# Graph attention on one core: the edge walk in one packed row of 1608 slots, eight at a time, instead of 849 steps of two slots

### What does this kernel compute?

```python
q = (x @ Wq.T + bq).reshape(N, 32, 8) * 32 ** -0.5
k = (x @ Wk.T + bk).reshape(N, 32, 8)
v = (x @ Wv.T + bv).reshape(N, 32, 8)
s = einsum('edh,edh->eh', q[src], k[dst])
m = segment_max(s, src)
e = exp(s - m[src])
z = segment_sum(e, src)
out = segment_sum((e / z[src])[:, None, :] * v[dst], src)
y = layernorm(x + out.reshape(N, 256) @ Wo.T + bo)
```

### What does the change do?

The slots that are in use, 40 or fewer of each tile, are laid one tile behind the other in one row (`picks`, `masks`), padded to 1608 slots, and walked in 201 batches of eight, whatever tile a slot belongs to. Scores of a batch are reduced, masked and turned to maxima by two scans with limits that reset at a tile's first slot. The rows of k and v lose the column of ones (the weight itself is written to that place of `pv`). The sum of a tile stays in one of eight PSUM banks over its slots: it is rescaled there once a batch, and ScalarE copies it out at each slot boundary, to the tile's place in `acc` where the tile changes and to a spare place where it does not. The bank of the next tile is zeroed by a matmul with zeros at each slot. q is loaded once a tile. Tile numbers are read from a table at each slot by VectorE, TensorE and ScalarE. Around the round, `keep_round` and `merge_round` save and merge sums of earlier rounds through DRAM; in the first round they do one entry each (of `merge_round` only the head is shown: a load of the entry, nine instructions of VectorE and one of ScalarE).

```diff
-KVW = D + VW
+KVW = 2 * D
+KVS = 520
...
+ACCS = TAB + 1
 B = 8
-STEPS = C // G + (E // P + (TILES - 1) * (G - 1)) // G
-LOOPS = (STEPS - 2) // B
-assert B % 2 == 0 and B % U == 0
+RING = 3
+ACT_SLOTS = 1
+QT = 4
+BANK = 512
+NS = -(-(C + E // P + 1) // B) * B
+BATCHES = NS // B
+LOOPS = BATCHES // (2 * RING)
+PIECE = NS // 4
+SW = HEADS * (B + 1)
...
-                    act.activation(kv_st[:, j, 0:D], kv_ps[j % 2][:, 0:D], ACT.Copy)
-                    act.activation(kv_st[:, j, D:KVW].rearrange("p (g w) -> p g w", w=HD + 1)[:, :, 0:HD],
-                                   kv_ps[j % 2][:, D:2 * D].rearrange("p (g w) -> p g w", w=HD), ACT.Copy)
+                    act.activation(kv_st[:, j, 0:KVW], kv_ps[j % 2][:, 0:KVW], ACT.Copy)
...
+def after(eng, signal, value):
+    if not isinstance(value, int) or value > 0:
+        eng.wait_ge(signal, value)
...
+        with nc.Fori(0, (gmax + (C - 1)) // C) as r:
+            some = ((r + 8191) >> 13) * (ACCS - 1) + 1
+            keep_round(nc, sem, some, kept, ones, acc, runmax)
             one_round(nc, sem, kv_rows, edge_keys, q_perm, ident, ones, upper, node_id, start_f, tile_deg,
-                      acc, runmax, cols, mask, step_tab, round_base)
-        finish(nc, sem, out, x_perm, ident, bias_parts, ones_b, wo_sb, node_id, acc)
+                      acc, runmax, round_base)
+            merge_round(nc, sem, some, kept, acc, runmax)
+        finish(nc, sem, out, x_perm, ident, bias_parts, ones_b, wo_sb, node_id, acc[:, VW:])
...
+def cleared(nc, used):
+    with nc.Block() as block:
+        @block.gpsimd
+        def _(pool):
+            numbers = range(used[0].num, used[-1].num + 1)
+            assert len(numbers) == len(used)
+            pool.dma_reset(numbers)
+            pool.sem_clear(numbers)
+def keep_round(nc, new_sem, some, kept, ones, acc, runmax):
+    used = [new_sem("kept_out"), new_sem("kept_clear")]
+    kept_out, kept_clear = used
+    with nc.Block() as block:
+        @block.sync
+        def _(sp):
+            with sp.Fori(0, some) as i:
+                tile = bounded(sp, i, ACCS - 1)
+                sp.dma_start(kept[bass.ds(tile * P, P), 0:VW], acc[:, bass.ds(tile * VW, VW)]).then_inc(kept_out, 16)
+                sp.dma_start(kept[bass.ds(tile * P, P), VW:], runmax[:, bass.ds(tile * HEADS, HEADS)]).then_inc(kept_out, 16)
+                sp.wait_ge(kept_out, i * 32 + 32)
+        @block.vector
+        def _(dve):
+            with dve.Fori(0, some) as i:
+                tile = bounded(dve, i, ACCS - 1)
+                dve.wait_ge(kept_out, i * 32 + 32)
+                dve.tensor_scalar(acc[:, bass.ds(tile * VW, VW)], ones[:, 0:1].to_broadcast([P, VW]), 0.0, None, ALU.mult)
+                dve.tensor_scalar(runmax[:, bass.ds(tile * HEADS, HEADS)], ones[:, 0:HEADS], M0, None, ALU.mult).then_inc(kept_clear, 1)
+                dve.wait_ge(kept_clear, i + 1)
+    cleared(nc, used)
...
+def merge_round(nc, new_sem, some, kept, acc, runmax):
...
+        picks = sb("picks", [P, NS + C], I16)
+        masks = sb("masks", [P, NS + C], BF16)
+        resets = sb("resets", [P, NS], BF16)
+        tab = sb("tab", [1, NS + 2], I32)
+        idx = sb("idx", [P, 2 * RING * B], I32)
+        kv = sb("kv", [P, RING * B, KVW])
+        q = sb("q", [P, QT * D])
+        pv = sb("pv", [P, 2, B + 1, VW])
+        s = sb("s", [P, 2, SW])
+        prefix, segmax, lims = sb("prefix", [P, SW]), sb("segmax", [P, RING, SW]), sb("lims", [P, 2, SW + 1])
+        zero_b = sb("zero_b", [32, VW], BF16)
...
+                    dve.scalar_tensor_tensor(part, outside, float(OUTSIDE), part, ALU.mult, ALU.add).then_inc(combined, 1)
+                    dve.wait_ge(combined, r + 1)
+                dve.wait_ge(packed, TILES)
+                did(dve.tensor_scalar(masks[:, :], picks[:, :], float(OUTSIDE), NEG, ALU.is_ge, ALU.mult))
+                settle()
+                did(dve.tensor_scalar(picks[:, :], picks[:, :], COL_MASK, None, ALU.bitwise_and))
+                dve.wait_ge(tab_ready, 1)
                 settle()
                 dve.tensor_scalar(round_base[:, :], round_base[:, :], float(C), None, ALU.add).then_inc(runs_ready, 1)
...
+                def look_up(kk, b, c):
+                    v = dve.value_load(tab[0:1, bass.ds(at_slot(kk, b, c), 1)], min_val=0, max_val=ACCS * P - 1)
+                    dve.reg_mov(tile_r[c % 2], v & (P - 1))
+                def prod(kk, b, c):
+                    j = (b % RING) * B + c
+                    tile = bounded(dve, tile_r[c % 2], TILES)
+                    dve.wait_ge(kv_in[j], turn(kk, b) * 16 + 16)
+                    dve.wait_ge(q_in, tile * 16 + 16)
+                    dve.tensor_tensor(kv[:, j, 0:D], kv[:, j, 0:D], q[:, bass.ds((tile & (QT - 1)) * D, D)],
                                       ALU.mult).then_inc(prod_made, 1)
+                def old_maximum(kk, b):
+                    dve.wait_ge(prefixed, batch(kk, b))
+                    dve.tensor_copy(s[:, b % 2, :].rearrange("p (h c) -> p h c", c=B + 1)[:, :, 0],
+                                    prefix[:, :].rearrange("p (h c) -> p h c", c=B + 1)[:, :, B]).then_inc(old_copied, 1)
+                def slots_of(b):
+                    return s[:, b % 2, :].rearrange("p (h c) -> p c h", c=B + 1)[:, 1:B + 1, :]
+                def scores(kk, b):
+                    r0 = (b % RING) * B
+                    dve.wait_ge(prod_made, at_slot(kk, b + 1, 0))
+                    dve.tensor_reduce(slots_of(b), kv[:, r0:r0 + B, 0:D].rearrange("p c (h d) -> p c h d", d=HD),
                                       AX.X, ALU.add).then_inc(scored, 1)
+                    dve.wait_ge(scored, batch(kk, b) + 1)
+                    dve.tensor_tensor(slots_of(b), slots_of(b),
+                                      masks[:, bass.ds(at_slot(kk, b, 0), B)].unsqueeze(2).to_broadcast([P, B, HEADS]),
+                                      ALU.add).then_inc(masked, 1)
+                def maxima(kk, b):
+                    dve.wait_ge(lims_ready, batch(kk, b) + 1)
+                    dve.wait_ge(masked, batch(kk, b) + 1)
+                    dve.wait_ge(old_copied, batch(kk, b) + 1)
+                    dve.tensor_tensor_scan(prefix[:, :], lims[:, b % 2, 0:SW], s[:, b % 2, :], 0.0, ALU.min, ALU.max).then_inc(prefixed, 1)
+                    dve.wait_ge(prefixed, batch(kk, b) + 1)
+                    after(dve, flushed, at_slot(kk, b - RING + 1, 0))
+                    dve.tensor_tensor_scan(segmax[:, b % RING, ::-1], lims[:, b % 2, :][:, :0:-1], prefix[:, ::-1], 0.0,
+                                           ALU.min, ALU.max).then_inc(topped, 1)
+                def differences(kk, b):
+                    dve.wait_ge(topped, batch(kk, b) + 1)
+                    dve.tensor_tensor(s[:, b % 2, :], s[:, b % 2, :], segmax[:, b % RING, :], ALU.subtract).then_inc(diffs_made, 1)
+                def weigh(kk, b):
+                    r0 = (b % RING) * B
+                    dve.wait_ge(exp_made, batch(kk, b) + 1)
+                    m = B - ACT_SLOTS
+                    dve.tensor_tensor(pv[:, b % 2, 1:m + 1, :].rearrange("p c (h w) -> p c h w", w=HD + 1)[:, :, :, 0:HD],
+                                      kv[:, r0:r0 + m, D:KVW].rearrange("p c (h d) -> p c h d", d=HD),
+                                      weights_at(b % 2, 1, m + 1).unsqueeze(3).to_broadcast([P, m, HEADS, HD]),
+                                      ALU.mult).then_inc(weighed, 1)
+                def rescale(kk, b):
+                    v = dve.value_load(tab[0:1, bass.ds(at_slot(kk, b, -1), 1)], min_val=0, max_val=ACCS * P - 1)
+                    bank = bounded(dve, v & 7, 7)
+                    dve.wait_ge(summed, at_slot(kk, b, 0))
+                    a = heads_of(sum_ps[:, bass.ds(bank * BANK, VW)])
+                    dve.tensor_tensor(a, a, weights_at(b % 2, 0, 1)[:, 0, :].unsqueeze(2).to_broadcast([P, HEADS, HD + 1]),
+                                      ALU.mult).then_inc(rescaled, 1)
+                def score_batch(kk, b, cs):
+                    for c in cs:
+                        prod(kk, b, c)
+                        look_up(kk, b, c + 2)
+                def body(kk, b, first=False, last=False):
+                    if not last:
+                        score_batch(kk, b + 1, range(B // 2))
+                    weigh(kk, b)
                     if not first:
+                        rescale(kk, b)
                     if not last:
+                        old_maximum(kk, b + 1)
+                        score_batch(kk, b + 1, range(B // 2, B))
+                        scores(kk, b + 1)
+                        maxima(kk, b + 1)
+                        differences(kk, b + 1)
...
+                def gather(kk, b, first=False):
+                    pool.wait_ge(idx_ready, batch(kk, b) + 1)
                     if not first:
+                        pool.wait_ge(weighed, freed)
+                        pool.wait_ge(act_weighed, freed)
```

(164 more changed lines are left out.)

376 lines of the change are left out of this document (132 added, 244 removed).

### What does the profiler show before the change?

The page is one execution under the profiler, slowest core; times in us unless marked ns, Lnnn a source line. Parts: engine busy times, 40 slices in busy tenths (PEclk is TensorE's granted clock), DMA queues, the critical chain, the costliest instruction groups (busy, mean ns, idle before and its releaser), DMA issues. The chain is left out here.

```text
span 3649.2 us, 81094 instructions
## 1 busy us (share of the span) xinstructions
PE 2404.8 (66%) x8615; PEld 1288.1 (35%) x8615; DVE 2997.1 (82%) x9476; ACT 2290.9 (63%) x9987; POOL 2359.5 (65%) x2269
## 2 busy tenths in 40 slices
PE   2887786630005777777777777777777777777787
PEld 2776543320002333333333333333333333333354
DVE  8877887982116998898899899899999999987687
ACT  0111022210006888888888888888898888987766
POOL 3334200757677777777777777777777777777455
PEclk9998897765558999999999999999999999998799
DMA  1221172576316888888888888888888888888844
GB/s 37 71 70 60 50 129 87 151 255 182 103 16 191 242 244 240 238 247 238 239 244 244 238 248 244 236 249 246 244 250 244 249 247 249 251 237 210 161 145 136
DMA packets 384358, 699.01 MB, mean 192 GB/s; under 512 B 67526, under 2 KB 253030, under 8 KB 384152
## 3 DMA queue, kind: packets, MB, share of 16 engines
q0 software_dynamic: 153088, 492.76, 48.3%
q1 hardware_dynamic: 218506, 204.47, 17.8%
q10 hardware_dynamic: 12702, 1.10, 0.8%
HBM read 619.59 MB, written 78.70 MB: 191 GB/s over the span
## 5 line engine op out<-in xcount | busy, mean ns | idle before, releaser
L945 POOL DMA_INDIRECT kv<-kv_rows,idx x1698 | 1793.2, 1056 | 551.2 <-issue 377.6
L997 ACT ACTIVATE pv<-kv,s 128x33 f32<-128x33 f32 x6792 | 1621.9, 310 | 56.5 <-ACT s L991 35.6
L1059 PE MATMUL sum_ps<-pv,ident 128*128 128x264 f32 x1698 | 620.7, 448 | 660.5 <-DVE pv L847 659.5
L807 DVE TENSOR_TENSOR prod<-kv,q 128x512 f32<-128x512 f32 x849 | 587.1, 691 | 172.8 <-DMA kv<-kv_rows,idx 162.6
L1063 PE MATMUL sum_ps<-pv,ident 128*128 128x264 f32 x1698 | 594.7, 433 | 72.8 <-DVE pv L855 64.2
L1061 PE MATMUL sum_ps<-pv,ident 128*128 128x264 f32 x1698 | 608.1, 440 | 37.8 <-ACT pv L997 19.3
L1059 PEld LDWEIGHTS sum_ps<-pv,ident 128*128 128x128 f32 x1698 | 258.9, 192 | 1020.6 <-DVE pv L847 1020.6
L814 DVE TENSOR_REDUCE s<-prod 128x16 f32<-128x512 f32 x849 | 576.3, 679 | 8.5 <-issue 0.3
L1063 PEld LDWEIGHTS sum_ps<-pv,ident 128*128 128x128 f32 x1698 | 273.0, 193 | 322.6 <-DVE pv L855 306.2
L1061 PEld LDWEIGHTS sum_ps<-pv,ident 128*128 128x128 f32 x1698 | 265.9, 192 | 342.4 <-ACT pv L997 333.7
L847 DVE TENSOR_TENSOR pv<-kv,s 128x264 f32<-128x264 f32 x849 | 367.0, 432 | 1.9
(11 more groups left out here) (167 smaller groups left out, 2765.1 us busy)
## 6 DMA issues: line engine op xcount, KB each, us to landing
q<-q_perm SPq DMA_DIRECT2D x849, 128.0 KB
kv<-kv_rows,idx POOLq DMA_INDIRECT x1698
kv_rows<-kv_st SPq DMA_DIRECT2D x98, 260.0 KB, 3.7
xt_sb<-in_xT SPq DMA_DIRECT2D x98, 128.0 KB, 3.3
node_rows<-q_st SPq DMA_DIRECT2D x98, 128.0 KB, 3.6
x_perm<-hots SPq DMA_DIRECT2D x1, 12544.0 KB, 40.1
q_perm<-kv_st SPq DMA_DIRECT2D x98, 128.0 KB, 1.9
x<-x_perm SPq DMA_DIRECT2D x98, 128.0 KB, 2.0
```

Source lines behind the costliest of these rows:

```text
L807: dve.tensor_tensor(prod[:, :, :], kv[:, j, :, 0:D], q[:, j, :].unsqueeze(1).to_broadcast([P, G, D]), ALU.mult).then_inc(prod_made, 1)
L945: pool.indirect_dma_start(out=kv[:, j, g, :], out_offset=None, in_=kv_rows, in_offset=bass.IndirectOffsetOnAxis(ap=idx[:, j, g:g + 1], axi ...
L997: last = act.activation(pv[:, b, V * VW + at_h:V * VW + at_h + HD + 1], kv[:, j, V, D + at_h:D + at_h + HD + 1], ACT.Copy, scale=s[:, b, V ...
L1059: pe.matmul(sum_ps[b][:, 0:VW], ident[:, :], pv[:, b, g * VW:(g + 1) * VW], start=g == 0, stop=False)
```

### What were the times without the change?

| | before |
|---|---|
| median of 3 runs | 3676.54 us (3654.36 to 3685.13) |
| the profiled execution | 3651.06 us, span 3649.2 us |
| busy share, VectorE | 82% |
| busy share, TensorE | 66% |
| busy share, GpSimd | 65% |
| busy share, ScalarE | 63% |
| mean busy share of the 16 DMA engines, 1500 to 3300 us | 0.84, at 244 GB/s |
| granted TensorE clock, 1500 to 3300 us | 0.99 |

### Faster or slower?

Run time went up by 20.3%.

The kernel after takes 4422.55 us (median of 4 runs, 4421.15 to 4425.3) against 3680.84 us for the kernel before in the same comparison: ratio 1.2029, 95% interval 1.1964 to 1.2094. The prediction was 3637 us with a range up to 3820 us. The profiled execution took 4425.3 us, its span is 4423.5 us, 774 us over the 3649.2 us of before.

A forecast was written before the change was run, and what follows sets the result against it. GpSimd's gathers were taken to set the walk's pace, VectorE close behind; at 11.0 us a batch the walk gives back 94 us and work outside adds 55: 3676 - 94 + 55 = 3637 us, range 3545 to 3820.

The forecast's parts named there:

- paced by its gathers: Edge walk before: 1607 gathers at 1056 ns plus 308 ns idle fill 2193 of 2300 us together with the gathers of `cols`.
- VectorE's data work: Walk after, per batch of eight: products 3.4, reduction 2.3, weighing 2.0, rescaling 0.43, small rows about 1.3; 9.4 us.
- The work outside the walk: Added: 30 us saving, merging and clearing semaphores, 10 packing rows, 15 longer first fill and last drain; 55 us.
- part of this shows, so I take 11.0 us a batch: Walk after: VectorE's look-up behind each 0.42 us product is only partly hidden; 11.0 us a batch, 2211 us against 2305.
- way to slower: Eight look-ups set VectorE's pace at some 0.75 us a product: batch 12.0 us, walk 2412, kernel 3838; slower by over 1%: 0.33.
- 123 us for 90 gathers fewer: Edge walk: 90 of 1698 gathers removed, at 1.364 us each, are 123 us.
- 10.9 us of gathers a batch: Walk after: one batch of eight costs GpSimd 10.9 us, 201 batches 2193 us.

### Why was the prediction wrong?

The forecast was a small gain, 3637 us, and the kernel took 4422.55 us, ratio 1.2029 (1.1964 to 1.2094).

**The main cause.** Two limits came up at once, side by side, and the forecast mis-sized the one and left out the other. VectorE now reads a table and computes registers between two products: a product of 0.43 us starts every 1.19 us, and with a pause where its loop turns, 6.2 us of a batch of 15.4 us are idle time of VectorE. It waits for no other engine in nearly all of it, so this chain set the pace. Close behind it stands TensorE, which went through the walk at a granted clock of 0.50 (1.2 GHz), 1.51 us a slot or 12.1 us a batch, and was idle for the 3.3 us that were left of each batch, most of it waiting for VectorE to rescale the sum and for its own look-up behind that (1.2 us from the end of the rescaling to the first matmul). With VectorE's look-ups left out, all but one a batch, the kernel took 4151.63 us, with TensorE's gap between batches filled 4340.06 us, with both 3723.42 us: 271 and 82 us alone, 699 of the 742 us together. Filling the gap meant moving TensorE's first look-up and zeroing of a batch ahead of its wait and adding four matmuls. Taken one after the other, leaving out VectorE's look-ups was worth 271 us, that move 241 us more (3910.78 us), and the four matmuls, with which the clock rose from 0.50 to 0.87, another 187 us (3723.42 us).

**What held.** The kernel before is paced by its gathers, 1056 + 308 ns each. That the two add up to the whole stretch would be so for any engine; what shows it is that the idle ahead of a gather is 0.3 us each time in its walk, the gap that back-to-back gathers of another tensor also have (305 ns), where the kernel after has a wait of 5 us in the mean about once a batch. VectorE's data work was costed at 9.4 us a batch and measured 9.15. The work outside the walk was put at 55 us; the walk started 35 us later and what follows it grew by 3 us.

**The step that failed: "part of this shows, so I take 11.0 us a batch".** The step in question is what the table look-ups cost VectorE in a batch of eight slots. The forecast had seen 0.94 us pass between two starts with a look-up between them and knew that a product is too short to hide one. It then charged 1.6 us a batch, 11.0 less the 9.4 of VectorE's data work. The trace charges 0.76 us between two products that follow one another and 0.46 us ahead of the reduction and of the weighing: 5 us a batch ahead of the products alone, with the pause at the loop's edge in it (649.8 us over 130 batches), and 6.2 us in all (2000 less 1189 us, over 130). The batch took 15.4 us. The forecast's own way to slower named this cause but put a product at 0.75 us instead of 1.19, hence 3838 us, and the range ended at 3820 us, below even that.

**What was left out: TensorE.** It was not costed at all. At the full clock a slot's pair of passes takes 0.71 us. But each slot also got a zeroing matmul, and the granted clock, 0.99 before, stayed at 0.50. So even a VectorE without look-ups meets TensorE at 14.0 us a batch. One look-up and one zeroing of TensorE, placed behind the wait for the rescaled sum, are part of this: with them ahead of the wait, and still at 0.50, a batch took 12.8 us and the kernel 3910.78 us instead of 4151.63. And the full clock would not have given TensorE all of its time back: with both edits a slot still took 1.38 us in the timeline, 0.45 us of it idle for its own look-up.

**What was left out: the loop's edge.** Once in six batches VectorE paused 3.6 to 4.5 us before the first product: a batch there took 18.8 to 19.9 us against 14.1 to 15.1. Over 33 turns at about 4.5 us that is some 150 us, by this estimate. No data was awaited, and one of the queues that carry instructions shows more traffic:

```profile
q14 instruction: 491, 4.02, 0.3%
```

In the kernel before the same line says 41 packets and 0.34 MB, and without VectorE's look-ups, where the pause is gone, 266 and 2.18 MB. That the pause is code being fetched is likely from this, and no run isolated it. The Trainium skill, "Runtime: NRT & Kernel Launch", section on instruction fetch mechanics, says that a taken branch whose target is not in the fetched window forces a fetch of it before execution can go on; the trace agrees in kind, by this pause and these packets.

**What the saved gathers were worth in this walk: nothing.** The forecast counted 123 us for 90 gathers fewer and 10.9 us of gathers a batch. Even with look-ups, first look-up of TensorE and zeroing all out of the way, where VectorE waits for gathered rows again (308 us of 1700), the kernel took 3658.87 us, ratio 0.9975 (0.9953 to 0.9997). A batch was 11.6 us there, 201 batches 2324 us, against 849 steps of 2.715 us, 2305 us. The gathers had become dearer, 1142 ns in the mean for 1056: one that starts under the new 2.03 us weighing lasts until 0.9 us after it (2.41 us in one case, where its neighbours take 1.00). With both edits in, the mean was 1176 ns, and with the weighing cut into seven short products besides 1029 ns, though that kernel, at 3741.15 us, was no faster. The Trainium skill, "SBUF — State Buffer", section "Who interferes with whom", says that a VectorE instruction with two inputs in SBUF contends with a GpSimd instruction that reads SBUF, through a pair of ports that they share and of which the page says that it is locked for one of them. The traces agree: the gathers under the long two-input weighing are held until it has ended, and the reduction, 2.29 us long and with one input, has gathers of 1.00 us under it. The same section infers that a `tensor_tensor` does not hold up the generation of descriptors; the gathers here, which read their indices from SBUF, were held up by one, and the measurement decides.

**What stays open.** Why the clock stays low. TensorE at 95% busy was granted 0.50, with the zeroing matmuls and 0.7 us of idle a batch; at 61% busy without them it was granted 0.74; with four float32 matmuls in the gap, 0.72 to 0.87. Busy time alone does not order these, and pauses alone do not either. What share of the 742 us the clock has by itself is known in one place only: 187 us, with VectorE's look-ups gone and TensorE's first one moved, and less the time of the four matmuls that raised it. The run without VectorE's look-ups also left out the wait for q, ahead of which the trace shows 13 us of idle, and the computed address of q; what each of these cost apart is open too.

### What carries over to other kernels?

Count what an engine does between its instructions as well as the instructions: a value read from a table hides behind a 2 us instruction (no idle ahead of the rescaling here) and not behind a 0.4 us one (0.76 us of idle), so work cut to one short instruction per slot shows it. Cost every engine for the new shape, the idle ones too, at the clock that it may have, and look for the second limit: here two edits that gave 2% and 6% alone gave 16% together. Longer batches of work on VectorE are not free either, when GpSimd starts gathers beside them.

### What did the runs show of the hardware?

- A table look-up with its register work leaves 0.76 us of idle on VectorE behind a 0.43 us product and none behind a 2.03 us weighing. On TensorE, behind a wait, a look-up and the zeroing matmul after it cost 1.2 us a batch.
- TensorE can be 95% busy through a walk and be granted 0.50 throughout.
- A gather that GpSimd starts under a 2.03 us VectorE product of two inputs takes 1.6 to 2.8 us instead of 1.00 and ends 0.9 us after it; under a 2.29 us reduction it takes 1.00 us.
- A turn of this kernel's long loop cost VectorE 3.6 to 4.5 us, and there is no such pause without its look-ups, where the loop has fewer instructions.
